# Two graph layers on one core: the turned attention weights exchanged by four on-chip copies per half head in place of a store and a read-back, with the work around them re-placed

## The chip, the cores and the metric

The kernel runs on one core of a Trainium2 chip. The metric is the device time of one launch in microseconds, as the median of several runs. A profiled execution of the same program gives the trace that is read below; its durations are from that one execution. Engines are named as the profile does: PE is TensorE, DVE is VectorE, ACT is ScalarE, POOL is GpSimd, SP is SyncE, which issues all the DMAs here.

## What is computed

32 batches of 512 tokens with 512 features, in float32, go through two layers: an attention over a graph with 8 heads of 64, and a graph convolution. Both have a layer norm with a ReLU ahead and a residual sum behind.

```python
h = jnp.maximum(_layernorm(x, axis=-1), 0.0)
# layer 0
q = (h @ Wq + bq).reshape(b, n, 8, 64)   # k and v alike
scores = jnp.einsum('bihd,bjhd->bhij', q, k) / jnp.sqrt(jnp.float32(64))
mask = jnp.where(adj == 0, jnp.float32(-1000000000.0), jnp.float32(0.0))
weights = jax.nn.softmax(scores + mask[None, None, :, :], axis=-1)
x = x + jnp.einsum('bhij,bjhd->bihd', weights, v).reshape(b, n, 512)
# layer 1
h = jnp.maximum(_layernorm(x, axis=-1), 0.0)
norm_adj = adj * deg_inv_sqrt[:, None] * deg_inv_sqrt[None, :]
support = jnp.einsum('bni,io->bno', h, weight)
x = x + jnp.einsum('nm,bmo->bno', norm_adj, support) + bias
```

## The kernel before

**Numbers in two parts.** Products run in a fast float format (fp32r). Each operand is kept as a rounded high part and a low part (the rest). ACT writes the high part from PSUM, DVE or POOL subtracts it from the value for the low part. A linear product takes three terms (L24), the scores and the weighing two.

**Steps.** A batch has 8 heads of 4 row tiles, so 32 steps n = 0 to 31. Each engine goes through the same 32 steps in its own loop over the batches and meets the others only at semaphores, so an engine may be a step ahead of or behind another. The first two batches, which lack groups of work, and the last one are written out; 29 batches run in a loop.

**TensorE** in step n: the scores of the tile four ahead (L409), two or three parts of the linear groups (L353, L397), and the weighing of half of a half head (L433). The order of the groups is the table ORDER (L41): L is the last product of the batch two back; K, Q and V are the keys, queries and values; G is adj times the normed features; X is the transpose of the next batch's normed input. Groups take three PSUM banks in turn, so a group waits for the eviction of the group three places ahead. PARTS (L48) says how many parts a step has. G2 ends in step 20 and G3, two places of the table after X2, begins in step 21 in the same bank as G2. X0 is in step 16.

**A score tile** goes through DVE, which adds the mask and takes the minimum (`mask_scores`, L688), ACT, which takes the exponent (L536), and DVE again, which turns 32 x 32 blocks of the tile into `blocks` (`turn`, L698). DVE in step n does the mask of the tile that PE makes in step n, and turns tile n + 3. There are three score banks, so the scores of step n need the turn that DVE does in step n - 2.

**Half heads.** Two turned tiles are a half k (0 to 15 in a batch). The blocks of a half lie in the wrong partitions: what belongs to partition 4c + b of quarter q is in partition 32q + c. SP stores the half to a DRAM tensor `exchange` (`store_blocks`, L291) and, when that has landed, reads it back in the new order into one of four slots of PTLO (`load_blocks`, L297). ACT rounds it into PTHI (`pt_hi_part`, L541, two slots), POOL leaves the rest in PTLO (`pt_lo_part`, L888), and PE weighs the values with both, in two steps, into `o_bank`. `blocks` has two slots, so the turn of half k waits for the store of half k - 2.

**After a head** ACT copies the lower half of `o_bank` (`o_lower_half`, L546), DVE adds the upper one (`o_add`, L701); after a pair of heads PE transposes the sum (`turn_out`, L438), DVE divides by the row sums (`normalise_out`, L712), and POOL adds it to `acc` (`add_attention`, L869), after `add_bv` (L860) has added the bias. ACT's copy for head 2p + 2 waits until pair p has been added to `acc`.

**Layer norms.** Statistics are DVE's (`ln_stats`, L722), the power -1/2 is POOL's (`rstd`, L850, set 1 for the second layer and 0 for the next batch's first), scaling with the ReLU is ACT's (`ln_apply`, L553). For the second layer ACT then rounds (`h1_hi_part`, L560) and POOL takes the rest (`h1_lo_part`, L882) into H1. When a row block of H1 is done, SP loads that row of `acc` for the next use (`load_acc`, L277).

**Places.** The tables of L50 to L59 give the step in which each of these small pieces stands, by row block; the places of the roundings of half heads, of the head and pair work, and of `add_bias` and `add_bv` are written in the `batch` functions. Each queue runs strictly in that order.

**Key doubling.** The scores read the keys from both halves of the partitions. SP copies them on the chip (`double_k`, L271, two copies of 64 partitions), in the steps that K_DOUBLE (L58) names; pair 0 of the next batch is copied in step 25 and read in step 28, pair 2 in step 9 and read in step 12.

## Time and profile before

| | us |
|---|---|
| median of 3 runs | 3514.28 |
| lowest, highest | 3502.65, 3517.71 |
| profiled execution | 3513.93 |
| span of its trace | 3511.9 |
| PE busy | 3062.2 (87%) |
| DVE busy | 2521.7 (72%) |
| ACT busy | 2242.2 (64%) |
| POOL busy | 1957.4 (56%) |
| DMA, share of 16 engines | 63.5%, 711 MB |
| TensorE clock granted, mean | 0.948 |

Busy time alone says little where four engines pass a tile from one to the next in fixed order: what counts is which wait ends last at each step. The granted clock is 1 at 2.4 GHz and 0.5 at 1.2 GHz.

### The profile page before, as it was taken

The page shows a single profiled execution, that of the slowest core. Times are in us where ns is not written, and L with a number is a line of the kernel's source. Part 1 is how long each engine was busy: PE and PEld are TensorE (multiplying, and loading weights), DVE is VectorE, ACT ScalarE, POOL GpSimd, SP SyncE. Part 2 cuts the span into 40 slices and gives each one's busy share as a digit, 9 for nine tenths or more (in the row PEclk, how much of TensorE's full clock was granted, in tenths as well). Part 3 has the DMA queues.
Part 4 walks back from the last instruction along what each step waited for, and adds up shares of the span by engine and source line. Part 5 has one row for each costly group of instructions (what it writes and reads, how often), then busy time and mean ns, then how long its engine had stood idle before and what let it go on. Part 6 is the DMA issues. An engine that isn't in the chain of part 4 may idle for free.

```text
span 3511.9 us, 58072 instructions
## 1 busy us (share of the span) xinstructions
PE 3062.2 (87%) x16400; PEld 2625.4 (75%) x16400; DVE 2521.7 (72%) x5202; ACT 2242.2 (64%) x4113; POOL 1957.4 (56%) x1223
## 2 busy tenths in 40 slices
PE   6788899888988888988889998888998888998986
PEld 4677777777777777777777877777777777777775
DVE  6667777777777777777777777777777777776763
ACT  5566666666666666666666666666666666666662
POOL 1456555566555565555665555665555655555653
PEclk8899999999999999999999999999999999999998
DMA  5566666666666666666666666666666666666662
GB/s 180 186 192 210 211 207 210 199 206 210 215 205 192 201 213 207 218 208 196 204 210 214 210 205 197 206 211 215 208 208 201 211 209 209 213 201 192 210 196 100
DMA packets 423859, 710.95 MB, mean 202 GB/s; under 512 B 27792, under 2 KB 289936, under 8 KB 423824
## 3 DMA queue, kind: packets, MB, share of 16 engines
q1 hardware_dynamic: 423824, 710.52, 63.5%
q8 instruction: 17, 0.28, 0.0%
q14 instruction: 18, 0.15, 0.0%
HBM read 341.32 MB, written 301.99 MB: 183 GB/s over the span
## 4 chain that ended last, share of the span: by engine, by line
issue 46%; POOL 38%; DVE 7%; DMA 5%; PE 2%; ACT 1%; POOLq 1%; SPq 0%; DVEq 0%; ACTq 0%
POOL PTLO L891 22%; POOL H L885 4%; POOL acc L865 4%; DMA exchange<-blocks 3%; POOL acc L873 3%; POOL rstd L852 2%; DVE stats L723 2%; DVE KS L665 1%; POOL res L880 1%; PE group_bank L353 1%; DVE score_bank L688 1%; DVE blocks L698 1%; DMA PTLO<-exchange 1%; DVE osum L706 1%; POOL mv L853 0%
## 5 line engine op out<-in xcount | busy, mean ns | idle before, releaser
L891 POOL TENSOR_TENSOR PTLO<-PTLO,PTHI 128x1024 fp32r<-128x1024 f32 x512 | 1224.8, 2392 | 1304.0 <-ACT PTHI L543 1304.0
L536 ACT ACTIVATE score_bank<-score_bank,nmin 128x512 f32<-128x512 f32 x1024 | 676.0, 660 | 661.6 <-DVE nmin L688 651.0
L688 DVE CUSTOM_DVE_ANT_0 score_bank<-score_bank,mask 128x512 f32<-128x512 f32 x1024 | 708.1, 692 | 332.9 <-PE score_bank L409 324.5
L409 PE MATMUL score_bank<-KS,QS 128*128 128x512 f32 x2048 | 696.3, 422 | 198.9 <-DVE blocks L698 106.2
L698 DVE STREAM_TRANSPOSE blocks<-score_bank 128x512 f32<-128x512 f32 x1024 | 728.0, 711 | 9.4 <-ACT score_bank L536 8.7
L543 ACT CAST PTHI<-PTLO 128x1024 fp32r<-128x1024 f32 x512 | 536.2, 1047 | 221.0 <-DMA PTLO<-exchange 194.1
L433 PE MATMUL o_bank<-PTHI,VS 128*128 128x256 f32 x2048 | 560.1, 294 | 113.0 <-POOL PTLO L891 113.0
L433 PE MATMUL o_bank<-PTLO,VS 128*128 128x256 f32 x2048 | 546.4, 288 | 0.0
L433 PEld LDWEIGHTS o_bank<-PTHI,VS 128*128 128x128 f32 x2048 | 402.5, 197 | 156.3 <-POOL PTLO L891 115.5
L409 PEld LDWEIGHTS score_bank<-KS,QS 128*128 128x128 f32 x2048 | 326.5, 197 | 230.0 <-DVE blocks L698 124.1
L353 PE MATMUL group_bank<-AT,H 128*128 128x512 f32 x1488 | 416.5, 417 | 75.2 <-DVE H L675 75.2
L353 PEld LDWEIGHTS group_bank<-WV,hT 128*128 128x128 f32 x3072 | 439.1, 213 | 19.7
L353 PE MATMUL group_bank<-WV,hT 128*128 128x256 f32 x3072 | 440.3, 303 | 0.0
L433 PEld LDWEIGHTS o_bank<-PTLO,VS 128*128 128x128 f32 x2048 | 401.5, 196 | 33.4
L353 PEld LDWEIGHTS group_bank<-AT,H 128*128 128x128 f32 x1488 | 293.7, 199 | 152.2 <-DVE H L675 82.8
L353 PE MATMUL group_bank<-hT,WQ 128*128 128x512 f32 x1536 | 399.0, 392 | 0.9 <-DVE WQ L644 0.9
L353 PE MATMUL group_bank<-hT,WK 128*128 128x512 f32 x1536 | 398.3, 395 | 1.4 <-DVE hT L673 1.4
L353 PE MATMUL group_bank<-W,H 128*128 128x512 f32 x1536 | 388.7, 396 | 0.0
L353 PEld LDWEIGHTS group_bank<-hT,WK 128*128 128x128 f32 x1536 | 292.0, 190 | 68.5 <-DVE WK L644 1.6
L353 PEld LDWEIGHTS group_bank<-W,H 128*128 128x128 f32 x1536 | 289.2, 188 | 69.3
L353 PEld LDWEIGHTS group_bank<-hT,WQ 128*128 128x128 f32 x1536 | 288.3, 188 | 65.7 <-DVE WQ L644 1.3
L665 DVE SCALAR_TENSOR_TENSOR KS<-group_bank,bk_cols,KS 64x512 fp32r<-64x512 f32 x256 | 191.4, 748 | 171.6 <-ACT KS L515 169.4
(69 smaller groups left out, 3468.0 us busy)
## 6 DMA issues: line engine op xcount, KB each, us to landing
exchange<-blocks SPq DMA_DIRECT2D x512, 512.0 KB, 4.9
PTLO<-exchange SPq DMA_DIRECT2D x512, 512.0 KB, 4.3
KS<-KS SPq DMA_DIRECT2D x256, 256.0 KB, 6.0
hn<-in_x_dram SPq DMA_DIRECT2D x128, 256.0 KB, 5.2
acc<-in_x_dram SPq DMA_DIRECT2D x128, 256.0 KB, 3.2
out_dram<-res SPq DMA_DIRECT2D x128, 256.0 KB, 5.2
blocks<-in_L_gnn_Wk_dram SPq DMA_DIRECT2D x1, 1024.0 KB, 7.8
res<-in_L_gnn_Wq_dram SPq DMA_DIRECT2D x1, 1024.0 KB, 10.4
```

What stands on the lines that cost most here:

```text
L353: mm = nc.tensor.matmul(psum[:, cols], wide(l), moving(r), start=(c == 0 and n == 0), stop=(stop and n == 2))
L409: mm = nc.tensor.matmul(score_bank[score_place(TB * h + i)][:], QS[:, pair % 2, h % 2, P * i:P * i + P], KS[:, pair % 2, h % 2, s], start= ...
L433: mm = nc.tensor.matmul(o_bank[h % 2][:, 256 * half:256 * half + 256], VS[:, j, h % HEADS].rearrange("p s d -> p (s d)"), moving, start=(j ...
L536: nc.scalar.activation(scores[:], scores[:], ACT.Exp, scale=-1.0, bias=nmin[:, h, i:i + 1], accum_out=sums[:, h, i:i + 1]).then_inc(exp_do ...
L543: nc.scalar.copy(PTHI[:, k % 2].rearrange("p m q r -> p q m r"), PTLO[:, k % 4].bitcast(F32)).then_inc(pt_hi, 1)
L665: last = nc.vector.scalar_tensor_tensor(lo, psum[rows, :], cols[rows, i:i + 1], hi.bitcast(F32), ALU.add, ALU.subtract)
L688: nc.vector.tensor_tensor_reduce(scores[:], scores[:], mask[:, i], 1.0, 3.4e38, ALU.add, ALU.min, nmin[:, h, i:i + 1]).then_inc(masked, 1)
L698: nc.vector.transpose(to[:, :, :, i % 2], score_bank[score_place(m)][:].rearrange("p (j c b) -> p b j c", j=TB, b=4)).then_inc(turned, 1)
L865: nc.gpsimd.tensor_tensor(acc[:, :, cols], acc[:, :, cols], bv_rows[:, cols].unsqueeze(1).to_broadcast([P, TB, P]), ALU.add).then_inc(acc_ ...
L873: nc.gpsimd.tensor_tensor(acc[:, :, cols], acc[:, :, cols], osum[:], ALU.add).then_inc(att_added, 1)
L885: nc.gpsimd.tensor_tensor(H1[:, LO, :, t], acc[:, t].rearrange("p (c n) -> p c n", n=P), H1[:, HI, :, t].bitcast(F32), ALU.subtract).then_ ...
L891: nc.gpsimd.tensor_tensor(PTLO[:, k % 4], PTLO[:, k % 4].bitcast(F32), PTHI[:, k % 2].rearrange("p m q r -> p q m r").bitcast(F32), ALU.su ...
```

## The change

The DRAM tensor is gone. For each half SP waits until both tiles are turned and the PTLO slot is free, and then issues four copies from `blocks` to PTLO, one for each 32 partitions of the source. One semaphore for each PTLO slot takes the place of the two sets; DVE's turn of half k now waits for that of half k - 2.

```diff
-            def store_blocks(b, k):
+            def exchange(b, k):
 
                 sp.wait_ge(turned, 2 * (HALVES * b + k + 1))
-                sp.dma_start(exchange[k % 4].rearrange("q (c b) e -> (q c) (b e)", b=4),
-                             blocks[:, k % 2]).then_inc(blocks_stored[k % 2], 16)
-
-            def load_blocks(b, k):
-
-                sp.wait_ge(blocks_stored[k % 2], 16 * (HALVES // 2 * b + k // 2 + 1))
                 if not isinstance(b, int) or HALVES * b + k > 3:
                     sp.sem_inc(sp_gate, 1)
                     sp.wait_ge(pv_done, HALVES * b + k - 3)
-                sp.dma_start(PTLO[:, k % 4].bitcast(F32).rearrange("p q m r -> p q (m r)"),
-                             exchange[k % 4].rearrange("q p e -> p q e")).then_inc(blocks_loaded[k % 4], 16)
+                for q in range(4):
+                    sp.dma_start(PTLO[:, k % 4, q].bitcast(F32).rearrange("p m r -> p (m r)"),
+                                 blocks[32 * q:32 * q + 32, k % 2].rearrange("c (b e) -> c b e", b=4)
+                                 ).then_inc(exchanged[k % 4], 16)
...
                     if n % 2 == 0 and not (last and n // 2 + 1 >= HALVES):
-                        store_blocks(b, n // 2 + 1)
-                    if n % 2 == 1 and not (last and n // 2 + 1 >= HALVES):
-                        load_blocks(b, n // 2 + 1)
+                        exchange(b, n // 2 + 1)
...
                 if m % 2 == 0:
-                    need(dve, blocks_stored[k % 2], 16 * (HALVES // 2 * b + k // 2))
+                    need(dve, exchanged[(k - 2) % 4], 64 * (HALVES // 4 * b + (k - 2) // 4 + 1))
```

Half k is rounded in step 2k + 1 (before: 2k + 2) and weighed in steps 2k + 3 and 2k + 4 (before: 2k + 4 and 2k + 5). What follows a head or a pair moves with it: the copy and the sum of head h from step 4h + 8 to 4h + 7, the turn-out, the division and the sum of a pair each one step earlier, except the last pair's sum on POOL, which stays in step 6. The second layer's and the input's small pieces get new steps:

```diff
-X1_STATS = (7, 7, 7, 8)
-X1_APPLY = (9, 9, 10, 10)
-X1_HI = (10, 10, 11, 11)
-X1_LO = (11, 11, 12, 13)
-X_STATS = (3, 5, 9, 10)
+X1_STATS = (6, 6, 6, 7)
+X1_RSTD = 8
+X1_APPLY = (9, 9, 9, 10)
+X1_HI = (9, 10, 10, 10)
+X1_LO = (10, 10, 11, 12)
+X_STATS = (3, 5, 8, 9)
+X_RSTD = 11
...
-ACC_LOAD = (12, 12, 13, 13)
+ADD_BIAS = (6, 6, 7, 8)
+ADD_BV = (13, 17, 19, 21)
+ACC_LOAD = (11, 11, 12, 13)
...
+ROUND_LAG, WEIGH_LAG = 5, 7
+
+
+def rounded(n):
+
+    return (n - ROUND_LAG) // 2 + 2 if (n - ROUND_LAG) % 2 == 0 else None
+
+
 def weighed(n):
 
-    return (n // 2 - 2, (0, 1)) if n % 2 == 0 else ((n - 5) // 2, (2, 3))
+    since = n - WEIGH_LAG
+    return since // 2 + 2, (0, 1) if since % 2 == 0 else (2, 3)
+
+
+def head_after(n, later):
+
+    since = n - WEIGH_LAG - later
+    return since // TB if since % TB == 0 else None
```

Before, rstd of set 1 stood in step 8, of set 0 in step 12, `add_bias` in steps 7 and 8 (two rows each), `add_bv` in steps 14, 17, 19 and 21.

Three places in the queues, all from the second batch. The first is SP's queue in steps 8 to 12, before; KS<-KS are the key copies of pair 2, L281 the rows of acc.

```order
L294 DMA exchange<-blocks 128x1024
L303 DMA PTLO<-exchange 128x4x256
L274 DMA KS<-KS 64x1024
L275 DMA KS<-KS 64x1024
L294 DMA exchange<-blocks 128x1024
L303 DMA PTLO<-exchange 128x4x256
L294 DMA exchange<-blocks 128x1024
L281 DMA acc<-in_x_dram 128x512 x2
```

and the same steps in the changed kernel:

```order
L324 DMA PTLO<-blocks 128x1x256 x4
L302 DMA KS<-KS 64x1024
L303 DMA KS<-KS 64x1024
L324 DMA PTLO<-blocks 128x1x256 x4
L309 DMA acc<-in_x_dram 128x512 x2
```

The store and the read-back, with SP's wait between them, are four copies in a row; the key copies stand behind four issues, and the acc rows a step earlier.

The second is ACT's queue in steps 19 to 21, before. L536 is the exponent, L551 the lower half of head 3, L543 the rounding of a half head, L527 the high part of G2, L525 that of X2 and X3.

```order
L536 ACTIVATE score_bank,sums<-score_bank,nmin 128x512
L551 COPY osum<-o_bank 64x512
L543 CAST PTHI<-PTLO 128x4x8x32
L527 CAST H<-group_bank 128x512
L536 ACTIVATE score_bank,sums<-score_bank,nmin 128x512
L525 CAST hT<-group_bank 128x512 x2
```

and changed:

```order
L571 COPY osum<-o_bank 64x512
L563 CAST PTHI<-PTLO 128x4x8x32
L556 ACTIVATE score_bank,sums<-score_bank,nmin 128x512
L547 CAST H<-group_bank 128x512
L556 ACTIVATE score_bank,sums<-score_bank,nmin 128x512
L545 CAST hT<-group_bank 128x512
```

The lower half and the rounding of half 9 stood right ahead of G2's high part in step 20; they now stand ahead of the exponent of step 19.

The third is POOL's queue from step 6 to step 10, before. The first row is the sum of the last pair, L880 is `add_bias`, L852 to L857 are rstd of set 1, L891 is the low part of halves 3 and 4.

```order
L873 TENSOR_TENSOR acc<-acc,osum 128x4x128
L880 TENSOR_TENSOR res<-acc,b1_rows 128x512 x2
L852 TENSOR_TENSOR rstd1<-var1,half 128x4
L853 TENSOR_SCALAR mv1<-mv1 128x4
L857 TENSOR_TENSOR var1<-mv1,rstd1 128x4
L891 TENSOR_TENSOR PTLO<-PTLO,PTHI 128x1024
L880 TENSOR_TENSOR res<-acc,b1_rows 128x512 x2
L891 TENSOR_TENSOR PTLO<-PTLO,PTHI 128x1024
```

and changed:

```order
L896 TENSOR_TENSOR acc<-acc,osum 128x4x128
L903 TENSOR_TENSOR res<-acc,b1_rows 128x512 x2
L914 TENSOR_TENSOR PTLO<-PTLO,PTHI 128x1024
L903 TENSOR_TENSOR res<-acc,b1_rows 128x512
L875 TENSOR_TENSOR rstd1<-var1,half 128x4
L876 TENSOR_SCALAR mv1<-mv1 128x4
L880 TENSOR_TENSOR var1<-mv1,rstd1 128x4
L903 TENSOR_TENSOR res<-acc,b1_rows 128x512
L914 TENSOR_TENSOR PTLO<-PTLO,PTHI 128x1024
```

The low part of half 3 stood behind rstd and now stands ahead of it.

## Rows read from the trace of the kernel before

**Rows 1.** Busy time by window, 106 us of the middle; engine: us busy (instructions).

```profile
2176.00:2282.00 106.00, 94.25 (x514) 80.92 (x514) 78.16 (x163) 69.58 (x128) 61.29 (x39) 0.97 0.65 208
```

**Rows 2.** Longest of the waits of PE over the span: us in total, times, longest.

```profile
PE o_bank L433 <- POOL PTLO L891: 113.0, 41, 3.4
```

**Rows 3.** Timeline of PE, one batch: start, us, operation, [wait before <- releaser].

```profile
2103.34 0.62 PE L409 MATMUL score_bank<-KS,QS 128*128 128x512 f32 x2
...
2114.60 0.39 PE L433 MATMUL o_bank<-PTHI,VS 128*128 128x256 f32 x1 [3.08 <-POOL PTLO L891]
...
2133.99 0.73 PE L409 MATMUL score_bank<-KS,QS 128*128 128x512 f32 x2 [2.43 <-DVE blocks L698]
...
2137.10 0.66 PE L397 MATMUL group_bank<-ident,hn 128*128 128x128 f32 x4 [0.98 <-ACT hn L557]
...
2138.06 0.62 PE L409 MATMUL score_bank<-KS,QS 128*128 128x512 f32 x2
...
2148.53 0.62 PE L409 MATMUL score_bank<-KS,QS 128*128 128x512 f32 x2
...
2152.07 1.96 PE L353 MATMUL group_bank<-AT,H 128*128 128x512 f32 x6 [2.48 <-DVE H L675]
...
2155.39 1.20 PE L409 MATMUL score_bank<-KS,QS 128*128 128x512 f32 x2
...
2174.79 0.49 PE L409 MATMUL score_bank<-KS,QS 128*128 128x512 f32 x1 [1.79 <-DMA KS<-KS]
```

**Rows 4.** Timeline of DVE, step 7 of the same batch.

```profile
2103.92 1.88 DVE L723 BATCH_NORM_STATS2 stats<-acc 128x6 f32<-128x512 f32 x3 [1.44 <-POOL acc L873]
```

**Rows 5.** Timeline of POOL in the same batch.

```profile
2123.64 2.40 POOL L891 TENSOR_TENSOR PTLO<-PTLO,PTHI 128x1024 fp32r<-128x1024 f32 x1 [1.77 <-ACT PTHI L543]
...
2136.55 1.27 POOL L873 TENSOR_TENSOR acc<-acc,osum 128x512 f32<-128x512 f32 x1
```

**Rows 6.** Timeline of ACT in the same batch.

```profile
2113.89 0.66 ACT L536 ACTIVATE score_bank<-score_bank,nmin 128x512 f32<-128x512 f32 x1
...
2114.57 1.04 ACT L543 CAST PTHI<-PTLO 128x1024 fp32r<-128x1024 f32 x1
2115.51 1.14 ACT L563 CAST H<-acc 128x512 fp32r<-128x512 f32 x2
2116.55 1.52 ACT L557 ACTIVATE acc<-acc,var,rstd 128x512 f32<-128x512 f32 x2
...
2118.63 0.57 ACT L522 CAST VS<-group_bank 128x512 fp32r<-128x512 f32 x1
...
2128.87 0.81 ACT L557 ACTIVATE hn<-hn,var,rstd 128x512 f32<-128x512 f32 x1 [4.51 <-POOL var L857]
...
2130.25 1.38 ACT L515 ACTIVATE KS<-group_bank,bk_cols 64x512 fp32r<-64x512 f32 x2
...
2149.64 1.04 ACT L543 CAST PTHI<-PTLO 128x1024 fp32r<-128x1024 f32 x1 [0.63 <-DMA PTLO<-exchange]
```

**Rows 7.** DMA issues: operation, count, KB each, median us to landing.

```profile
exchange<-blocks SPq DMA_DIRECT2D x512, 512.0 KB, 4.9
PTLO<-exchange SPq DMA_DIRECT2D x512, 512.0 KB, 4.3
KS<-KS SPq DMA_DIRECT2D x256, 256.0 KB, 6.0
...
acc<-in_x_dram SPq DMA_DIRECT2D x128, 256.0 KB, 3.2
```

**Rows 8.** Window as in rows 1; last three: granted clock, DMA share, GB/s.

```profile
2117.00:2119.00 2.00, 2.00 (x11) 2.00 (x10) 0.06 (x1) 2.00 (x5) 2.00 (x2) 0.50 0.98 250
```

**Rows 9.** Timeline of SP's queue, step 25.

```profile
2167.55 0.47 SPq L274 DMA_DIRECT2D KS<-KS  x1
```

**Rows 10.** Chain of work that ended last, first batch: start, us.

```profile
123.00 5.18 DMA exchange<-blocks
...
128.67 5.57 DMA exchange<-blocks
```

More of the change, by code:

```diff
@@ L123, with pair_after, ours @@
 HALVES = 2 * HEADS
+ROUND_LAG, WEIGH_LAG = 5, 7
+def rounded(n):
+    return (n - ROUND_LAG) // 2 + 2 if (n - ROUND_LAG) % 2 == 0 else None
 def weighed(n):
-    return (n // 2 - 2, (0, 1)) if n % 2 == 0 else ((n - 5) // 2, (2, 3))
+    since = n - WEIGH_LAG
[3 more added lines that the diff above has]
+    return since // TB if since % TB == 0 else None
+def pair_after(n, later):
+    h = head_after(n, later)
+    return h // 2 if h is not None and h % 2 == 1 else None
+def ours(b, k, per, first):
+    return None if k is None or (first and k < 0) else (b, k) if k >= 0 else (b - 1, k + per)
 def soon(todo, h, q):
@@ L627, in _ @@
             after = straight(AFTER, AFTER_HAD)
-            pt_hi_part(BATCH - 1, HALVES - 1)
-            for h in (HEADS - 2, HEADS - 1):
-                o_lower_half(BATCH - 1, h)
+            for n in range(HEADS * TB, TB * (HEADS - 1) + WEIGH_LAG + 1):
+                done_head = head_after(n, 0)
+                if done_head is not None:
+                    o_lower_half(BATCH - 1, done_head)
+                kk = rounded(n)
+                if kk is not None and kk < HALVES:
+                    pt_hi_part(BATCH - 1, kk)
             for t in range(TB):
@@ L932, in _ @@
             batch(BATCH - 1, last=True)
-            pt_lo_part(BATCH - 1, HALVES - 1)
-            add_attention(BATCH - 1, PAIRS - 1)
+            for n in range(HEADS * TB, TB * (HEADS - 1) + WEIGH_LAG + 4):
+                kk = rounded(n)
+                if kk is not None and kk < HALVES:
+                    pt_lo_part(BATCH - 1, kk)
+                if pair_after(n, 3) is not None:
+                    add_attention(BATCH - 1, pair_after(n, 3))
             for t in range(TB):
```

86 lines of the change are left out of this document (41 added, 45 removed).

## The prediction

> **What bounds the kernel now.** I read the windows over whole batches first, then TensorE's waits, then TensorE's timeline of one batch, and only then the timelines of the engines that it waits for. A middle batch takes 106.0 us, and TensorE is busy for 94.3 of them [rows 1]. Nothing else is near that. So TensorE sets the pace, except where it waits, and the list of its waits [rows 2] is led by the low parts of the turned weights (POOL, 113.0 us). The timeline of one batch [rows 3] shows this one and three others, each once per batch at a fixed place. Let t be the time since step 8 of that batch began (2103.34). The weighing of step 10 waits 3.08 us (t = 11.3), the scores of step 16 wait 2.43 us (t = 30.7), the G3 group of step 21 waits 2.48 us (t = 48.7) and the scores of step 28 wait 1.79 us (t = 71.5). Step 17 begins at t = 34.7. After a wait the granted clock can be halved: 0.50 at t = 13.7 to 15.7 [rows 8], which makes a 3 us wait cost up to 1.7 us more.
>
> **The transfer itself.** What goes is a store that lands in 4.9 us and a read-back that is issued after it and lands in 4.3 [rows 7]: over 9 us from turned to landed. What comes is four copies of 128 KB. SP needs about 0.5 us for each (0.47 and a gap, [rows 9]), so the last leaves 1.5 us after the first. How long a quarter takes to land no row shows. The bounds are 3.2 us (acc rows, DRAM to SBUF, 256 KB) and 6.0 us (KS doubling, the only on-chip copy, 256 KB) [rows 7]. Together T, from turned to landed, is 4.7 to 7.5 us. I take 1.5 + 4.3 = about 6, since the read-back has the same 1 KB rows and the same target. Bandwidth is no bound: the KS copies alone moved 250 GB/s at a DMA share of 0.98 [rows 8], so 512 KB need 2.1 us, and half of the exchange's bytes are gone.
>
> The rounding on ACT comes three steps after the turn instead of four, and DVE's turn of half k+2 now waits for the landing of half k, also three steps later. Three steps are some 8 us. Counted from the turned tile to where ACT arrives, the tightest places leave 6.2 to 6.9 us, and DVE's turn 7.4. TensorE stands 1.5 to 2 us behind both. So T = 6 costs nothing, and T up to about 9 costs little.
>
> **Step 10.** Today DVE waits 1.44 us in step 7 for POOL's acc sum [rows 4], POOL's rstd waits for the variance that follows, and the low part of half 3 stands behind that on POOL. In the change this half's low part is ahead of the rstd, the attention sum is ready before DVE asks, and the statistics are a step earlier. Walked through, half 3's low part is done at t = 1.4, long before t = 8.2 when step 10's weighing asks. The wait goes.
>
> **What is late next.** ACT then. It enters step 9 at t = 6.7, because Q2's rounding in step 8 waits for DVE's crowded steps 6 to 8 in both kernels. From there by the spacing of its rows [rows 6], start to start: an exponent 0.68, rounding a half 0.94, rounding an H1 block or V 0.52, a scaling 0.74, K or Q 1.4. Half 4, three scalings and one H1 block end at 10.4; exponent 11.1; one scaling and three H1 blocks 13.3; exponent 14.0; V2 14.6. Today V2's rounding ends at 15.9 [rows 6], not much later, since four H1 blocks stand ahead of it in place of two. DVE's low part of V2 holds its turn of step 11 to 16.5 and the o sum to 17.2, and the turn-out is now in step 12, right behind that sum. So step 13 begins at 17.6. Of what step 10 costs today with its slow clock, 3.1 + 1.7 and some 0.9 of smaller waits, about 4 us return in steps 11 to 13.
>
> Then half 5 is rounded at 16.1, its low part done at 18.5 (2.40, [rows 5]), one H1 part 19.8, rstd and shift 21.4. ACT, today held 4.51 us at this place until t = 25.5 [rows 6], goes on there. One scaling and an exponent 22.8; K3 is rounded from there on, and as today (2130.25 to 2133.99, [rows 3, 6]) the scores of step 16 start 3.7 us later, at 26.6 instead of 30.7. But the transposes of X in step 16 need the last scaling of hn. Ahead of it ACT now has head 2's lower half, and that waits for POOL's attention sum of pair 0: last H1 part 22.7, acc row landed 26.0 (3.2 us, [rows 7]), bias 27.2, sum 28.6 (1.27, [rows 5]). Then lower half 29.2, half 7 at 30.2, Q3 31.6, scaling 32.4. X starts at 32.5, today at 33.8 [rows 3]. Step 17 begins at 33.4 instead of 34.7: **1.3 us**. TensorE waits there some 4 us in one piece instead of 2.43 and 0.98, so the clock may be halved behind it; I charge **0.6 us** of the possible 1.7.
>
> **Step 21.** G3 needs the bank of G2. Today ACT rounds G2 behind a lower half and half 9, whose landing it awaits 0.63 us [rows 6]; both move to step 19. In my walk DVE has G2's low part done when TensorE asks, within 0.1 us. Step 21 takes 6.9 us today (2148.5 to 2155.4) against 2.7 for its work (the rest is 2.48 of wait and 1.7 of slow clock): gain **4.1 us**, wait and slow clock together.
>
> **Step 28.** The K0 copies are issued at 2167.55 [rows 9], behind SP's wait for a store. In the change SP has only four issues ahead (2.1 us) after the turn of step 24, and the copies leave 1.6 us earlier. With the slow clock that sometimes follows: **1.9 us**. For the K2 copies of step 12 the four issues make a wait of up to 2 us, which the later wait of step 13 covers; without that cover it is 2 us.
>
> **Sum.** 1.3 + 4.1 + 1.9 - 0.6 = 6.7 us per batch, for 30 batches 201 us. In the first two batches and the last, which lack groups, the chain runs through the store: 21 pieces of about 5.3 us at a pitch of 5.7 [rows 10]. There half a period becomes (T + 2.7)/2 = 4.4 us or the work of DVE; I take 1.4 us for each of 21, 30 us. The profiled execution has 3513.9 us (span 3511.9), the median is 3514.3. So 3514 - 231 = about **3285 us**.
>
> **Rivals.**
> 1. *Less.* ACT's stretch from step 9 to 16 is walked too tightly, or T is 8 to 9 and roundings are late by 1 or 2 us. For it: ACT and POOL have no slack there, and three new neighbours stand in it. Price: 3 us per batch, 3375 us.
> 2. *More.* The acc row lands sooner or ACT enters step 9 sooner, and X in step 16 waits no longer: 4 us per batch more, 3165 us. Against it: four links (row, bias, sum, lower half) would all have to be shorter.
> 3. *Nothing.* T is near 9.5, as store and read-back were. What is gained in step 21 goes into roundings that come a step too early: 3514 us. Against it: the load of the same rows alone takes 4.3.
> 4. *Slower.* The four copies run one after the other. At 3.2 us each T is 12.8, DVE's turn waits for every exchange, and a half takes (12.8 + 2.7)/2 = 7.75 us: 512 of them are 3970 us. The turning point is T = 10.5, where a half takes today's 106/16 = 6.6 us. Against it: the two KS copies, issued 0.5 us apart, have a median landing of 6.0 us each, so the second does not start after the first has landed.
>
> The Trainium skill speaks for the fourth: DMA: Bandwidth & Descriptors, Rules for kernel authors, says of two transfers to disjoint partition halves that they serialize and asks for one large transfer. By its fixed cost of about 2.0 us per transfer, as an estimate from that page, four in series would give T = 9.2, which is the third rival's case. The KS rows of this trace show that transfers share the engines but not that they wait for each other's landing.
>
> **Chances.** Forecast 0.58 (3220 to 3345), less 0.17, more 0.12, nothing 0.06, slower 0.07. The range 3165 to 3410 leaves out the last two cases and part of the third. What this measurement tells from no change is about 0.5%. Faster by over 0.5%: 0.87; within: 0.06; slower: 0.07.
>
> **What would show it.** The period of a middle batch near 100 us. No wait of the weighing on POOL; waits of scores on turned tiles in steps 11 to 13 and 16; one wait of about 4 us of X on ACT's hn; no wait of G3 on H; at most 0.5 us on KS. Four copies landing within 5 to 7 us of the turn, no wait of DVE's turn on them. Wrong would be: a wait of DVE's transposes on the exchange, ACT's roundings waiting over 1 us each, or X in step 16 without a wait.

## The result, and the profile after

| | before | after |
|---|---|---|
| median of the runs | 3514.95 us | 3281.42 us |
| lowest and highest | 3502.65, 3517.71 | 3277.40, 3285.99 |
| span of the profiled execution | 3511.9 us | 3281.6 us |
| TensorE busy in it | 3062.2 us, 87% | 3005.0 us, 92% |
| mean granted TensorE clock | 0.948 | 0.962 |
| DMA traffic | 710.95 MB | 442.59 MB |

The ratio is 0.9342, with a 95% interval of 0.9316 to 0.9368. The forecast was 3285 us.

The window over one batch, as in [rows 1]:

```profile
2060.80:2160.00 99.20, 91.54 (x510) 78.63 (x509) 77.71 (x163) 69.31 (x128) 60.60 (x39) 0.98 0.55 136
```

This batch takes 99.2 us; the mean of the middle batches is 99.7 us, and 106.3 before. TensorE is busy for 91.5 us of the batch instead of 94.3, with nearly the same number of instructions. The DMA share falls from 0.65 to 0.55.

The waits of TensorE over the span (us in total, times, longest) answer to [rows 2]:

```profile
PE group_bank L416 <- ACT hn L577: 120.4, 32, 14.0
PE o_bank L462 <- DVE osum L729: 86.1, 36, 2.8
PE score_bank L428 <- DVE blocks L721: 17.3, 23, 3.2
...
PE o_bank L452 <- POOL PTLO L914: 12.4, 10, 2.6
PE score_bank L428 <- DMA KS<-KS: 6.0, 22, 0.4
```

The list has a new head. The wait for POOL's low parts went from 113.0 us to 12.4, and that of G3 for H, 75.2 us before, is gone. One wait grew, that of the transposes of X in step 16 for ACT's last scaling of hn (34.0 us before), and one is new, that of the turn-out of pair 0 in step 12 for DVE's o sum. Each stands once per batch.

TensorE's timeline of one batch, which starts step 8 at 2060.80 and answers to [rows 3]:

```profile
2060.80 0.62 PE L428 MATMUL score_bank<-KS,QS 128*128 128x512 f32 x2
...
2078.17 0.66 PE L462 MATMUL o_bank<-ident,osum 128*128 128x128 f32 x4 [2.56 <-DVE osum L729]
...
2087.53 0.73 PE L428 MATMUL score_bank<-KS,QS 128*128 128x512 f32 x2 [0.37 <-DVE blocks L721]
2093.89 0.85 PE L416 MATMUL group_bank<-ident,hn 128*128 128x128 f32 x4 [4.23 <-ACT hn L577]
...
2095.40 1.06 PE L428 MATMUL score_bank<-KS,QS 128*128 128x512 f32 x2
...
2106.98 0.71 PE L428 MATMUL score_bank<-KS,QS 128*128 128x512 f32 x2
...
2109.84 0.63 PE L428 MATMUL score_bank<-KS,QS 128*128 128x512 f32 x2
```

Steps 10 and 28 (no wait stands in them) and 21 (2106.98 to 2109.84) run at the pace of their work. Step 16 contains the largest wait. Behind it the scores take 1.06 us for two instead of 0.62; the granted clock of 2093.80 to 2096.40 is 0.58. Behind the 2.56 us wait of step 12 it stays at 1.00 in this batch, but not in all: of the 29 batches with this wait 15 have a lower clock behind it, 0.72 or less over the next 6 us, at waits of the same 2.5 to 2.8 us. Steps 10 to 13 take 15.5 us in the batches without it and 17.1 or 18.3 in the others.

The table has the mean length of the steps, over the 24 or 25 batches between 300 and 2950 us that have a record of every scores group. A step begins where TensorE is done with the step before it, so a wait ahead of a step's scores counts in that step. These are sums from the timelines, and each column adds up to the period. The table also has the two runs that carry the study, copies alone and placement alone:

| steps | before | after | copies alone | placement alone |
|---|---|---|---|---|
| 0 to 9 | 28.05 | 27.91 | 27.91 | 29.38 |
| 10 to 13 | 17.79 | 16.42 | 15.20 | 19.79 |
| 14 to 17 | 14.66 | 16.00 | 15.60 | 16.75 |
| 18 and 19 | 5.99 | 5.80 | 5.89 | 5.79 |
| 20 to 22 | 11.51 | 7.63 | 9.56 | 7.63 |
| 23 to 27 | 14.61 | 14.45 | 14.44 | 14.61 |
| 28 and 29 | 8.32 | 6.17 | 5.71 | 6.58 |
| 30 and 31 | 5.39 | 5.32 | 5.39 | 5.32 |

The DMA issues (operation, count, KB each, median us to landing) answer to [rows 7]:

```profile
PTLO<-blocks SPq DMA_DIRECT2D x2048, 128.0 KB, 2.7
KS<-KS SPq DMA_DIRECT2D x256, 256.0 KB, 3.7
hn<-in_x_dram SPq DMA_DIRECT2D x128, 256.0 KB, 3.0
acc<-in_x_dram SPq DMA_DIRECT2D x128, 256.0 KB, 2.9
```

By the median every transfer lands sooner, the untouched ones too: the KS copies in 3.7 us instead of 6.0. Now the queue of SP (start, us from the first to the last issue of the group, count) in steps 0 to 8, the kernel before first:

```profile
2194.75 0.38 SPq L303 DMA_DIRECT2D PTLO<-exchange  x1
2195.25 0.42 SPq L294 DMA_DIRECT2D exchange<-blocks  x1
...
2200.52 0.38 SPq L303 DMA_DIRECT2D PTLO<-exchange  x1
2201.02 0.42 SPq L294 DMA_DIRECT2D exchange<-blocks  x1
```

and after:

```profile
2142.54 2.55 SPq L324 DMA_DIRECT2D PTLO<-blocks  x4
2145.37 0.35 SPq L315 DMA_DIRECT2D hn<-in_x_dram  x1
2145.99 2.51 SPq L324 DMA_DIRECT2D PTLO<-blocks  x4
...
2151.80 2.50 SPq L324 DMA_DIRECT2D PTLO<-blocks  x4
```

Before, every store leaves here directly behind the read-back of the half before (0.50 us), and the read-back only once the store has landed. So SP has no pause here and needs 5.8 us for a half (2194.75 to 2200.52), while two of TensorE's steps take 5.6 there (28.05 for ten). The stores of halves 2, 3 and 4 leave 1.5 to 1.7 us after their tile is turned, by the median; in the changed kernel no half leaves more than 0.4 us after it. After, SP is done with a half in 2.5 us and then waits for DVE's next turned tile. Over the span SP waits 1849.3 us for its stores' landing before, and for DVE's turned tiles 526.8 us before and 1377.6 after. I had not read this queue as a cause when I predicted. The experiments are about it and about what placement is worth.

### The profile page after: what moved, and what is told of

It is laid out like the page before. It is cut to its first block, busy times and chain, and to the rows that moved or that the text cites. A ratio compares the mean times of both kernels' runs of the same rounds, so it can differ in the third digit from the quotient of the medians.

```text
span 3281.6 us, 58864 instructions
## 1 busy us (share of the span) xinstructions
PE 3005.0 (92%) x16400; PEld 2575.4 (78%) x16400; DVE 2524.0 (77%) x5202; ACT 2248.4 (69%) x4113; POOL 1960.0 (60%) x1223
## 2 busy tenths in 40 slices
DMA packets 374708, 442.59 MB, mean 135 GB/s; under 512 B 44176, under 2 KB 306320, under 8 KB 374672
## 4 chain that ended last, share of the span: by engine, by line
PE 58%; POOL 16%; issue 11%; ACT 4%; DVE 3%; DMA 3%; SPq 3%; POOLq 0%; ACTq 0%; DVEq 0%
PE group_bank L372 35%; PE score_bank L428 10%; PE o_bank L452 10%; POOL H L908 5%; POOL PTLO L914 4%; DMA out_dram<-res 3%; POOL res L903 2%; SPq L324 2%; PE group_bank L416 2%; POOL rstd L875 2%; ACT PTHI L563 1%; POOL acc L896 1%; POOL acc L888 1%; DVE score_bank L711 1%; ACT QS L535 1%
## 5 line engine op out<-in xcount | busy, mean ns | idle before, releaser
L428 PE MATMUL score_bank<-KS,QS 128*128 128x512 f32 x2048 | 680.2, 414 | 34.7 <-DVE blocks L721 17.3
L452 PE MATMUL o_bank<-PTHI,VS 128*128 128x256 f32 x2048 | 554.5, 292 | 12.5 <-POOL PTLO L914 12.4
L372 PE MATMUL group_bank<-hT,WK 128*128 128x512 f32 x1536 | 414.1, 407 | 1.1 <-DVE hT L696 1.1
L372 PE MATMUL group_bank<-hT,WQ 128*128 128x512 f32 x1536 | 406.6, 398 | 0.0
L372 PEld LDWEIGHTS group_bank<-WV,hT 128*128 128x128 f32 x3072 | 388.3, 189 | 16.8
L372 PE MATMUL group_bank<-WV,hT 128*128 128x256 f32 x3072 | 392.5, 281 | 0.0
L372 PEld LDWEIGHTS group_bank<-hT,WK 128*128 128x128 f32 x1536 | 300.6, 196 | 70.7 <-DVE WK L667 1.5
L688 DVE SCALAR_TENSOR_TENSOR QS<-group_bank,bq_cols,QS 64x512 fp32r<-64x512 f32 x256 | 191.9, 750 | 176.5 <-ACT QS L535 174.6
```

The source lines that it names most:

```text
L372: mm = nc.tensor.matmul(psum[:, cols], wide(l), moving(r), start=(c == 0 and n == 0), stop=(stop and n == 2))
L428: mm = nc.tensor.matmul(score_bank[score_place(TB * h + i)][:], QS[:, pair % 2, h % 2, P * i:P * i + P], KS[:, pair % 2, h % 2, s], start= ...
L452: mm = nc.tensor.matmul(o_bank[h % 2][:, 256 * half:256 * half + 256], VS[:, j, h % HEADS].rearrange("p s d -> p (s d)"), moving, start=(j ...
L688: last = nc.vector.scalar_tensor_tensor(lo, psum[rows, :], cols[rows, i:i + 1], hi.bitcast(F32), ALU.add, ALU.subtract)
```

## The experiments

Each run has its ratio to the kernel before, run beside it on the same chip, with the 95% interval.

**Placement alone.** The changed kernel with the old transfer:

```diff
-                for q in range(4):
-                    sp.dma_start(PTLO[:, k % 4, q].bitcast(F32).rearrange("p m r -> p (m r)"),
-                                 blocks[32 * q:32 * q + 32, k % 2].rearrange("c (b e) -> c b e", b=4)
-                                 ).then_inc(exchanged[k % 4], 16)
+                sp.dma_start(exchange[k % 4].rearrange("q (c b) e -> (q c) (b e)", b=4),
+                             blocks[:, k % 2]).then_inc(blocks_stored[k % 2], 16)
...
+                sp.wait_ge(blocks_stored[k % 2], 16 * (HALVES // 2 * b + k // 2 + 1))
...
+                sp.dma_start(PTLO[:, k % 4].bitcast(F32).rearrange("p q m r -> p q (m r)"),
+                             exchange[k % 4].rearrange("q p e -> p q e")).then_inc(blocks_loaded[k % 4], 16)
```

> The changed kernel's places with the old store and read-back through DRAM. My theory: from turned to landed takes over 9 us again, while rounding comes only three steps (some 8 us) after the turn, so ACT waits for the landing at most roundings, PE waits for turned tiles or low parts now and then, and the wait on the key copies (1.8 us per batch) is back; the wait of G3 in step 21 stays small. 3400 to 3480 us. Rival 'the places do it': within 20 us of the changed kernel (3281). Rival 'the transfer does it': 3500 us or more.

Measured: 3503.40 us, ratio 0.9955 (0.9930 to 0.9980). By the table, placement wins 3.9 us in steps 20 to 22 and 1.7 in 28 and 29, and pays nearly all back: 1.3 in steps 0 to 9, 2.0 in 10 to 13 and 2.1 in 14 to 17. TensorE's waits show where:

```profile
PE group_bank L425 <- ACT hn L586: 142.9, 32, 13.5
PE score_bank L437 <- DMA KS<-KS: 112.3, 61, 4.1
PE score_bank L437 <- DVE blocks L730: 107.9, 93, 3.2
```

The KS copies are late behind the stores, and ACT's roundings, now a step earlier, wait for the read-back. The expectation of 3400 to 3480 us missed; its rival "the transfer does it" has the number.

**Copies alone.** The kernel before with four direct copies in place of store and read-back (the same edit the other way round), everything else where it was.

> The kernel before with the four on-chip copies alone, all places as before. My theory: gains the wait on the key copies (2.2 us per batch), the landing wait ahead of G2 (about 0.6), and some 30 us in the first and last batches; the waits of step 10 (low part behind rstd), of step 16 and most of step 21 stay. 514 less 30 x 2.8 and 30: 3400 us (3380 to 3430). Rival 'the transfer does it': 3300. Rival 'the places do it': 3490 or more.

Measured: 3281.31 us, ratio 0.9311 (0.9265 to 0.9357), against 3281.42 of the full change. The expectation of 3380 to 3430 us missed here too. The transfer alone brings the whole gain, and the placement, on top of it, nothing. TensorE's waits are other ones than after the full change:

```profile
PE score_bank L400 <- DVE blocks L689: 119.5, 55, 3.4
PE o_bank L424 <- POOL PTLO L882: 68.3, 39, 3.1
PE group_bank L344 <- DVE H L666: 51.3, 31, 2.1
```

No wait for KS is left, the wait for POOL's low parts falls by 45 us without a place of POOL being touched, and that of G3 for H is about 0.8 us per batch shorter. The table says the same: with the copies in place, placement gains 1.9 us in steps 20 to 22 and loses 1.2 in steps 10 to 13, 0.4 in 14 to 17 and 0.5 in 28 and 29. It does take waits away, but others come in their place. This fells the account that a place takes each wait away.

Why the low part of step 10 comes sooner with no place touched, the trace of the kernel before shows. These rows of ACT and POOL stand ahead of the wait of [rows 4], in the same batch:

```profile
2099.10 1.05 ACT L543 CAST PTHI<-PTLO 128x1024 fp32r<-128x1024 f32 x1 [1.80 <-DMA PTLO<-exchange]
2100.23 2.41 POOL L891 TENSOR_TENSOR PTLO<-PTLO,PTHI 128x1024 fp32r<-128x1024 f32 x1 [3.27 <-ACT PTHI L543]
2102.59 1.29 POOL L873 TENSOR_TENSOR acc<-acc,osum 128x512 f32<-128x512 f32 x1
```

The chain to step 10 begins at the landing of half 2: ACT rounds it, POOL takes its low part, then the sum of the last pair, for which DVE's statistics wait, then rstd, then the low part of half 3. ACT waits 2.7 us for this landing, by the median of the middle batches. In copies alone it no longer waits for it, POOL's rstd starts 2.2 us earlier after the start of step 8, and step 10's wait is 1.86 us instead of 3.08.

**A theory for it.** Theory A: what the copies give back is SP's time. SP handles one half at a time and in order, so a wait for a landing in its queue delays all that stands behind: the next half, the K copies, rows. Its rival B: only the latency T, from turned to landed, counts. Two runs lengthen T by waits on SP, which hold its queue as well.

**All copies in series.** Each copy leaves after the one before it has landed:

```diff
+                    if q in (0, 1, 2):
+                        sp.wait_ge(exchanged[k % 4], 64 * (HALVES // 4 * b + k // 4) + 16 * (q + 1))
```

> The changed kernel, but SP issues each of the four copies only when the one before has landed. From turned to landed then takes 4 x 2.7 = 10.8 us in place of about 4.7. This is the price of the fourth rival of the prediction. By its formula, (T + 2.7)/2 a half, 6.75 us, 512 halves: 3460 us, and more for SP's other work: 3450 to 3600. If the place of the landing did not matter: 3281.

Measured: 5025.87 us, ratio 1.4262 (1.4189 to 1.4334). SP's queue in steps 0 to 8:

```profile
2528.47 8.69 SPq L324 DMA_DIRECT2D PTLO<-blocks  x4
...
2538.64 8.78 SPq L324 DMA_DIRECT2D PTLO<-blocks  x4
```

One half, with an hn load and a store of a row, costs SP 10.2 us here, and it has no pause. 5026 us over 512 halves are 9.8 us per half: SP's queue is the kernel's pace, and the expectation of 3450 to 3600 us, which went by the formula of the prediction, missed. A copy by itself lands in 2.6 us by the median, hardly sooner than the 2.7 us of four in flight.

**One landing wait per half.** The same wait for `q in (1,)`, `16 * (q + 1)`: the third copy leaves when two have landed.

> The changed kernel, but SP issues the third copy only when the first two have landed: from turned to landed about 6.8 us in place of 4.7, no other traffic and no other wait added. The prediction held that up to 9 us cost little: within 15 us of 3281. Rival, from the run with the old transfer in the new places (7.5 us from store to landing, 222 us slower): the landing is on the path well below 9 us, and 2 us more cost 1.5 to 4 us per batch: 3330 to 3400.

Measured: 3501.24 us, ratio 0.9942 (0.9910 to 0.9975). From the first issue to the last landing a half takes 6.8 us instead of 4.7, by the median, and the whole gain is gone. Both numbers that the expectation named, 3296 at most and 3330 to 3400, are missed. In steps 0 to 8:

```profile
2185.83 4.62 SPq L324 DMA_DIRECT2D PTLO<-blocks  x4
...
2191.93 4.81 SPq L324 DMA_DIRECT2D PTLO<-blocks  x4
```

SP has no pause: a half with its neighbours takes 6.1 us (2185.83 to 2191.93), and up to 6.4, against the 5.6 of two steps. The mean of step 10 is 7.40 us and of step 16 it is 10.14, with 5.89 of wait for hn.

Part of it is latency by itself. Half 1's copies leave 0.2 us after its tile is turned, behind nothing, and ACT waits for them all the same:

```profile
2187.18 1.05 ACT L565 CAST PTHI<-PTLO 128x1024 fp32r<-128x1024 f32 x1 [1.99 <-DMA PTLO<-blocks]
```

ACT is free for this rounding 5.0 us after the turn, here and in the full change, where the half landed 0.1 us before that.

**Which of the two, place or latency?** The same kernel, with the hn loads taken out of steps 0 to 8:

```diff
-                        if X_LOAD[t] == n and not last:
+                        if X_LOAD[t] == n and first:
...
+                        if X_LOAD[t] + 22 == n and not last and not nextlast:
+                            load_x(b + 2, t)
```

> The changed kernel with the third copy of a half issued only after the first two landed, as in the run before, and now with the loads of hn moved out of steps 0 to 8: the rows of the batch after next are loaded in steps 22, 24, 26 and 28. Nothing else differs, and every half still lands as late as before. Theory A, the queue: in steps 0 to 8 SP had 4.9 us for a half's copies and its wait, 0.7 for an hn load and 0.57 for an out store, together over the 5.4 us of two steps; without the loads it has about 5.5, so most of the loss comes back: 3330 to 3430 us. Theory B, the latency: what costs is that a half lands 4 to 5 us after its last copy could have left, wherever SP's other work stands: 3480 to 3505 us, as 3501 before.

Measured: 3463.81 us, ratio 0.9828 (0.9793 to 0.9863). 37 us of 220 return (40 by the ratios), less than theory A asked and more than B. Step 10 falls from 7.40 to 4.13 us, which is A's place. But step 12 rises from 4.70 to 6.22, step 28 from 3.09 to 4.47, and step 16 stays at 9.72:

```profile
PE group_bank L421 <- ACT hn L582: 186.7, 32, 12.7
PE score_bank L433 <- DMA KS<-KS: 122.4, 61, 3.7
```

The wait for KS was 34.6 us. Half of its growth is in step 28, where hn loads now stand ahead of K's copies in the queue; the other half is in step 12, which is reached 4.0 us sooner after step 8 while its copies leave 2.2 us sooner. The wait for hn in step 16 hardly moved (193.0 before). Its chain, as the prediction walked it, runs over POOL's bias, which needs the last acc row. From the run before this one:

```profile
2230.52 1.28 POOL L890 TENSOR_TENSOR acc<-acc,bv_rows 128x512 f32<-128x512 f32 x1 [2.76 <-DMA acc<-in_x_dram]
```

In both runs SP issues the last acc row 2.2 us after the H1 part that frees its place, since it is held by the copies of half 7 and their landing wait; in the full change it is 0.2 us. The row itself lands no later (3.0 to 3.1 us). These 2.0 us are most of the 2.3 to 2.5 by which the wait for hn grew, so the trace puts this share to the queue too. No run tests it by itself. What is left to the latency alone is, in this run, not much: ACT still waits 1.8 us for half 1, and steps 0 to 13 are 1.0 us longer than in the full change.

The same edit in the kernel before:

> The kernel before, with its store and read-back as they are, and only the loads of hn moved out of steps 0 to 8: the rows of the batch after next are loaded in steps 22, 24, 26 and 28. Theory A, the queue: SP's four hn issues of 0.5 to 0.6 us there, each ahead of a read-back or a store, fall away; a half takes SP about 5.0 us instead of 5.5, the low parts of step 10 come 1 to 2 us earlier: 3440 to 3490 us. Theory B, the latency of store and read-back: SP waits for every landing anyway, 3505 to 3520 us, as 3514 before.

Measured: 3567.32 us, ratio 1.0124 (1.0084 to 1.0163): slower, on neither theory's side. Step 10 keeps its wait (3.06 us for 3.08), and the mean of step 28 goes from 4.91 to 8.12 us:

```profile
PE score_bank L412 <- DMA KS<-KS: 138.0, 43, 5.0
PE o_bank L436 <- POOL PTLO L894: 109.4, 40, 3.1
```

The KS wait was 81.0 us before. K's copies for step 28 leave 2.9 us ahead of it instead of 5.5, and land as fast (the first in 5.9 us for 5.8). Two things make SP late there: each hn load takes it about 0.6 us, and beside these loads the stores of halves 12 and 13 take 5.2 and 5.1 us to land instead of 3.7 and 3.4, which SP waits for. So four loads of 256 KB cost 44 us by standing in steps 22 to 28, partly by their position in the queue and partly by what they do to the transfers beside them; the run does not part the two. For theory A this is half a confirmation: what stands ahead of K's copies is paid in TensorE time. In steps 0 to 8 the store of half 2 leaves 0.7 us after the turn instead of 1.5, but still needs 9.7 us to the landing of its read-back, and ACT waits 1.9 us for it instead of 2.7. So of the chain to step 10 only a smaller part is SP's lateness and the larger is the transfer's own time: that relief of the queue alone would cure step 10 is refuted.

**What is the placement worth with the copies in?** Copies alone, and rounding, low part and weighing each a step earlier:

```diff
-    return (n // 2 - 2, (0, 1)) if n % 2 == 0 else ((n - 5) // 2, (2, 3))
+    return ((n - 3) // 2, (0, 1)) if n % 2 else (n // 2 - 2, (2, 3))
...
-                        if q % 2 == 0 and (n > 0 or not first):
-                            pt_hi_part(b, n // 2 - 1)
+                        if q % 2:
+                            pt_hi_part(b, n // 2)
```

> As e2_old_places, and in addition the rounding, the low part and the weighing of a half one step earlier, as in the changed kernel; the work after heads and pairs and the second layer stay where they were. My theory: step 10 stops waiting (half 4's low part is behind rstd now, and is wanted one step later), part of that comes back in steps 12 to 16; in step 21 the wait loses the rounding ahead of G2 (1.0 us) but keeps the lower half (0.6). About 2 us per batch better than e2_old_places: 3340 us (3310 to 3370). Rival 'the re-placed head and second layer work carries the gain': no better than e2_old_places.

Measured: 3253.76 us, ratio 0.9226 (0.9180 to 0.9271), 28 us under copies alone. So the earlier rounding is worth 28 us, and the rest of the change's re-placing costs 28. That is less than half of the 2 us per batch expected. Steps 10 and 11 come down from 8.9 to 7.5 us; step 15 rises from 3.2 to 7.1, where the weighing of head 3 waits for DVE's division:

```profile
PE o_bank L424 <- DVE osum L705: 102.1, 32, 3.4
```

Ahead of that division DVE waits 3.56 us for ACT's high part of K3, and ACT had waited 2.38 us for POOL's rstd (at 2062.19 and 2060.10 in the trace). With the last two statistics a step earlier, `X_STATS` (3, 5, 8, 9), and rstd in step 10 instead of 12:

> As e4_round_early (on-chip copies, rounding and weighing a step earlier, the rest as before), and only the next batch's statistics (3, 5, 8, 9) and its rstd (step 10 in place of 12) earlier. Theory: its weighing of step 15 waits 3.2 us per batch for DVE's division, which stands behind K3's low part, which waits for ACT's hn scaling, which waits for rstd. With rstd two steps earlier this wait goes, or most of it: 3254 less 2 to 4 us per batch, 3130 to 3190. Rival: the wait comes from the place of the head work itself, then 3254 within 15 us.

Measured: 3250.25 us, ratio 0.9222 (0.9186 to 0.9258). 3.5 us less where 2 to 4 us per batch were expected: the expectation missed. The wait of step 15 falls from 3.4 to 0.9 us, but steps 18 and 19 take 9.5 us instead of 5.8, and waits for DVE take its place:

```profile
PE score_bank L400 <- DVE blocks L688: 87.1, 128, 3.2
```

**The wait of step 16, from the full change.** The last scaling of hn moves ahead of the lower half that waits for POOL:

```diff
-X_APPLY = (13, 14, 14, 15)
+X_APPLY = (13, 14, 14, 14)
```

> The changed kernel with one number changed: the last scaling of hn stands in step 14 on ACT, ahead of head 2's lower half, in place of step 15 behind it. My theory is that X in step 16 waits (120 us in all) because that scaling stands behind the lower half, which waits for POOL's sum, which waits for the bias and the acc row. Then the wait on hn goes; what is late next is Q3's rounding, still behind the lower half, so G1 in step 17 (same bank) and the scores of step 18 wait 0 to 2.4 us. 2 to 4 us per batch less: 3170 to 3220. Rival 'ACT is simply full there and the order inside it does not matter': 3281 within 0.5%.

Measured: 3231.45 us, ratio 0.9167 (0.9122 to 0.9212), 50 us under the change. X no longer waits (12.4 us over the span, all of it at the start). The expectation was 3170 to 3220 us. Step 17 now waits 1.90 us by the mean:

```profile
PE group_bank L372 <- DVE QS L688: 59.8, 31, 2.8
```

G1 needs the bank of Q3, which ACT rounds behind that same lower half. With `X_RSTD` one step earlier as well:

> As e3_scale_first, and POOL's rstd of the next batch one step earlier (step 10, ahead of half 5's low part, while POOL waits 3.4 us for that half). Theory: the stretch of steps 12 to 17 is one chain over POOL's queue; rstd ahead of the low part frees ACT's hn scaling 0.9 us earlier and everything behind half 5 on POOL 1.5 us earlier, so Q3's eviction and G1's wait (59.8 us in all in e3_scale_first) shrink: 1.5 to 2.5 us per batch less than 3231, 3155 to 3190. Rival 'ACT is full': within 10 us of 3231.

Measured: 3232.27 us, ratio 0.9173 (0.9137 to 0.9210): no gain, where 3155 to 3190 us were expected. POOL's timeline says what the lower half waits for:

```profile
1658.98 1.29 POOL L888 TENSOR_TENSOR acc<-acc,bv_rows 128x512 f32<-128x512 f32 x1 [2.31 <-DMA acc<-in_x_dram]
1660.42 1.29 POOL L896 TENSOR_TENSOR acc<-acc,osum 128x512 f32<-128x512 f32 x1
```

The acc rows. SP issued them at 1655.47, directly behind four copies that it had begun at 1652.71. The H1 part that frees the last row's place had ended at 1654.32. By the median the earlier rstd brings this end from 22.8 to 21.3 us after the start of step 8, but the row still leaves at 23.1, as it did without. So the 1.5 us that the last run won on POOL were lost in SP's queue. The next run only swaps them:

```diff
-ACC_LOAD = (11, 11, 12, 13)
+ACC_LOAD = (11, 11, 11, 11)
```

> The run with X's scaling ahead of the attention tail and rstd in step 10 (3232 us), with one more edit: the last two acc rows are loaded in step 11 instead of steps 12 and 13, so that they stand on SP ahead of the copies of half 7. Theory C, the chain of the attention tail starts at SP's queue: acc row, bias, POOL's sum, ACT's lower half, Q3, G1 of step 17 come up to 2.4 us earlier, and step 17's wait of 2.4 us shrinks: 3150 to 3200 us. Theory D, ACT is full between steps 9 and 17 whatever reaches it early: 3220 to 3245 us.

Measured: 3171.83 us, ratio 0.9002 (0.8969 to 0.9035). 60 us for the order of two issues on SP: theory C. The last row now leaves at 21.4. SP pays for it by standing still: its four acc issues take 6.99 us (2100.47), since the last two wait for POOL's H1 parts, and half 7's copies leave only behind them. No rounding waits for that half. Neither edit has this by itself: the earlier rstd alone gave nothing, and with the later one the last row already left 0.2 us after its H1 part. Step 17 takes 3.05 us instead of 5.60, the period is 96.2 us by the mean, and in the batch shown TensorE is busy for 90.81 us at full clock:

```profile
2176.00:2272.00 96.00, 90.81 (x512) 77.84 (x511) 78.14 (x162) 69.57 (x128) 60.88 (x39) 1.00 0.56 141
```

**The last wait.** The turn-out of pair 0 waits 2.6 us in step 12. Moved to step 13:

```diff
-                        done_pair = ours(b, pair_after(TB * h + q, 1), PAIRS, first)
-                        if done_pair:
-                            turn_out(*done_pair)
+                        for later in (1, 2):
+                            done_pair = ours(b, pair_after(TB * h + q, later), PAIRS, first)
+                            if done_pair and later == (2 if done_pair[1] == 0 else 1):
+                                turn_out(*done_pair)
```

> The fastest run so far (3172 us), with one more edit: TensorE turns pair 0's output in step 13 instead of step 12. There it waits 2.6 us once per batch for DVE's sum of the o halves, and step 12 takes 5.7 us for 3.1 us of work; a step later that sum is 0.4 us or more ahead. DVE's division of this pair, which reads what was turned, stays in step 13 and comes some 3 us later by its clock today. Theory E, a wait without slack behind it: 1.0 to 2.5 us per batch return, since ACT, which is busy without a gap from step 9 to step 12, sets a part of the steps behind: 3095 to 3140 us. Theory F, ACT is the limit of this whole stretch: the wait only moves to the next user of ACT's work, 3155 to 3180 us.

Measured: 3170.31 us, ratio 0.9008 (0.8991 to 0.9024): the same, theory F. Step 12 falls from 5.92 to 2.85 us and step 13 rises from 3.89 to 5.94. TensorE's timeline:

```profile
2102.07 0.73 PE L428 MATMUL score_bank<-KS,QS 128*128 128x512 f32 x2 [1.92 <-DVE blocks L722]
...
2105.16 0.60 PE L462 MATMUL o_bank<-ident,osum 128*128 128x128 f32 x4
```

ACT's timeline just before:

```profile
2099.48 0.58 ACT L543 CAST VS<-group_bank 128x512 fp32r<-128x512 f32 x1
```

and DVE's:

```profile
2100.09 0.69 DVE L693 TENSOR_TENSOR VS<-group_bank,VS 128x512 fp32r<-128x512 f32 x1 [2.83 <-ACT VS L543]
...
2101.30 0.71 DVE L722 STREAM_TRANSPOSE blocks<-score_bank 128x512 f32<-128x512 f32 x1
2102.04 0.68 DVE L730 TENSOR_TENSOR osum<-o_bank,osum 64x512 f32<-64x512 f32 x1
```

ACT works without a gap from 2090.45 to 2103.0. DVE waits 2.83 us for V2's high part, and the turned tile and the o sum both follow it, 0.7 us apart. Whichever of the two TensorE asks for first, it waits for ACT.

## Why the prediction was right, and where not

The time was right within 4 us, and TensorE's large waits came where the walk put them. The explanation of what brings the gain was wrong, and the closeness of the time is in part luck: several terms missed, and the misses cancel. By its own steps, in us of t from the start of step 8 of the batch shown:

| step of the walk | predicted | measured |
|---|---|---|
| V2's rounding ends | 14.6 | 14.6 |
| step 13 begins | 17.6 | 17.8 |
| first scaling of hn | 21.4 | 21.6 |
| scores of step 16 | 26.6 | 26.7 |
| lower half of head 2 | 28.6 | 29.3 |
| transposes of X | 32.5 | 33.1 |
| step 17 begins | 33.4 | 34.6 |

- **The transfer, T about 6.** Measured 4.7 from the first issue to the last landing, by the median: the fourth copy leaves 1.9 us after the first and lands in 2.8. The issue pitch of 0.63 us was above my 0.5, the landing under the 4.3 of the read-back. That is the lower bound of the range of 4.7 to 7.5. The landing was the mis-sized term. My rows were of transfers of 256 and 512 KB that had others beside them; how much each of the two makes was not measured.
- **"T = 6 costs nothing, and T up to about 9 costs little."** This failed. "The tightest places leave 6.2 to 6.9 us, and DVE's turn 7.4": measured in the changed kernel, half 1 leaves ACT 5.0 us and DVE's turn 5.6. With the T of 6 that I took, that rounding would have waited; that T came out at 4.7 is luck. T of 6.8 with one landing wait on SP brought the period back to 106.2 us. I had also never asked what a wait does to SP, the queue that issues everything.
- **"The KS copies alone moved 250 GB/s."** They were not alone in that window: a read-back issued at 2112.44 and a store issued at 2115.45 were in flight beside them. Nothing in the sum hangs on it.
- **Step 10's wait goes.** It went. The reason given, that rstd stood ahead of the low part, is a part of it: 1.2 of the 3.1 us go with the copies alone, by the landing of half 2.
- **Steps 10 to 17, 1.3 less 0.6.** They gave 1.4 in steps 10 to 13 and lost 1.3 in 14 to 17: nothing, against plus 0.7. The start of step 17 does come 1.3 us earlier after step 8 by the mean (34.3 us for 35.6), but as two errors of the same size: the walk put it at 33.4, 0.9 too early, and the batch that I compared with had it at 34.7, 0.9 earlier than the mean. The walk ran late by small amounts, 0.1 at the last H1 part, 0.4 at the landed acc row (it left 0.2 us after that part and took 3.1 to 3.4), 0.6 at X. The other mis-sized term is the clock. Steps 16 and 17 take 10.6 us, less 5.8 in the run that has neither wait nor slow clock, less 3.4 of wait, which leaves 1.3 us of slow clock against my 0.6. A further 0.9, the mean of steps 10 to 13 less their 15.5 us at full clock, follows the wait of step 12, where I had charged nothing.
- **Step 21, 4.1.** Steps 20 to 22 gave 3.9. The size is right. But half of it comes with the copies alone (2.0), and the placement brings the other half.
- **Step 28, 1.9.** Measured 2.2 in steps 28 and 29, and copies alone give 2.6. The reason given, SP's queue, is the smaller part: the K0 copies leave 6.6 us ahead of step 28 instead of 5.5, where 1.6 was predicted for this, and the second one lands in 3.9 us instead of 6.4.
- **Step 12's K2 copies and turn-out.** The KS wait is 0.18 us per batch where up to 2 were allowed, as the wait behind it covers it.
- **The sum.** 6.6 us per batch instead of 6.7. What steps 10 to 17 did not give, 0.6 us in small amounts of the other steps made up, to which the sum had given nothing. Over 30 batches that is some 199 us, and the first and last batches give some 31 (230.3 of the two spans, less 199) against 30.
- **The fourth rival.** The reason against it held: copies do not wait for each other's landing. Its price, (T + 2.7)/2 per half, let two halves run side by side. In the serial run SP itself waits for every landing, cannot begin the next half, and needs 9.8 us per half where the formula gave at most 7.75; what copies that went in series without holding SP would cost, no run shows. The Trainium skill (DMA: Bandwidth & Descriptors, Rules for kernel authors) says that two transfers to disjoint partition halves serialize, as they share the same DMA engines. Read as "one lands before the next begins", that is not what this case shows: four of 128 KB, 0.63 us apart, each land in 2.7 us, one alone in 2.6, and all four have landed in 4.7 where the serial run needs 10.6. The estimate of 9.2 for four in series, from that page's fixed cost, was thus 1.4 too low; the page gives that cost for transfers that GpSimd issues, and here SP issues them.

What fell is the step that ascribed each vanished wait to the place of an operation. Of the four corners (none, copies, placement, both: 3515, 3281, 3503, 3281 us) only the copies matter for the time. The walk was made for the changed kernel alone, and could not see that the old order ends at the same time with faster transfers. Right total, wrong cause. Walking the old order with the new T as well would have put the question. How the copies give the time back is known in parts. At half 2, ahead of step 10, and at the K0 copies, ahead of step 28, the traces show both, a shorter stay in SP's queue and, as the larger part, a shorter time to the landing; how the 234 us divide between the two stays open.

## What to carry to other kernels

A wait for a landing in the queue that issues the transfers occupies that queue, so its cost is not only latency but all that is queued behind; sum the queue's time per period (issues, landing waits) as for any engine, before asking whether the latency is hidden. Ask for each part of a compound change what it would do alone: here one corner had the whole gain. Behind it, the order of a few issues was worth as much as the placement of arithmetic: two loads of acc ahead of four copies brought 60 us (3232 to 3172) once rstd had made room for them, one scaling a step earlier 50 (3281 to 3231), and four loads moved to steps 22 to 28 cost 44 (3523 to 3567). An edit that brings nothing can still be half of a gain, where a second queue holds what it freed.

The version to keep is the change with X's scaling, rstd and the acc loads one place earlier: 3171.83 us, about 3.5% under the change. There ACT, busy without a gap from step 9 to 12, is the next thing to relieve.

## What the runs showed of the hardware

- Landings depend on what else is in flight. With the copies, median landings fell: KS copies 6.0 to 3.7 us, hn rows and output stores 5.2 to 3.0. The acc rows, in a quiet place, had 3.2 and now 2.9. The mean traffic, 202 and 135 GB/s, does not settle it: placement alone moves 203 GB/s, and its store lands in 3.3 us by the median instead of 4.9, its KS copies in 5.8.
- Copies of 128 KB from 32 partitions to 128 land in 2.7 us with four in flight 0.63 us apart, and in 2.6 us alone.
- SP issues one such copy per 0.63 us (2.50 us for four), while the 512 KB store and read-back took it 0.32 to 0.42 each.
- The granted clock behind a wait is not told by the wait's length alone. Behind 3.08 us in step 10 of the kernel before it fell in 27 of 28 batches from 250 us on (0.50 in [rows 8]), behind 1.5 to 4.3 us in step 16 of the changed kernel in 26 of 28, and behind 2.5 to 2.8 us in its step 12 in 15 of 29. In the kernel of 3172 us it is 1.00 over the whole batch shown, with a wait of 2.6 us in it, but the wait of step 12 is followed by a lower clock in 19 of 30.
